# Graph attention and a 30-step feed-forward scan: VectorE forms x1 + 1, statistics are joined, row sums come from a column of ones

### Which function is being tuned?

```python
# 64 graphs of 256 nodes, 256 channels, 4 heads of 64; adj holds 0 or 1 (1 with probability 1/64)
h  = layernorm(x)                        # no gain, no bias
Wh = (h @ W).reshape(B, N, 4, 64)
s_src, s_dst = Wh . a_src, Wh . a_dst
e  = leaky_relu(s_src[:, :, None] + s_dst[:, None], 0.2)
e  = where(adj != 0, e, -inf)
alpha = nan_to_num(softmax(e, axis=2))   # a row without an edge gives 0
x1 = x + elu(alpha @ Wh)
z  = layernorm(x1)
repeat 30 times:
    z = z + 0.01 * tanh(z); z = z * sigmoid(z)
    z = layernorm(z, ln_w, ln_b) @ ffn_W.T + ffn_b
return x1 + z
```

### What does the change do?

- The mask step takes negated scores (scale -1, minimum), so that the accumulated value is the negated maximum; one operation gives `nmx`. The leaky ReLU works on negated scores with a minimum, and the exponential has scale -1.
- `wh` is kept with 65 columns for each head, the last one a 1.0 written once; the attended product then carries the row sum in that column. ScalarE's exponential no longer accumulates. VectorE takes the reciprocal from PSUM, and one operation multiplies product, edge flag and reciprocal.
- VectorE forms x1 + 1 with two operations, min(exp(att), 1) + xres and max(att, 0) + that; GpSimd's two additions, VectorE's clamp and ScalarE's ReLU go. The 1 is taken from the constant added later.
- One bn_stats on the two tiles interleaved replaces two bn_stats and two aggregations; its third output is used as a sum of squares, with factors of C put into epsilon and gain.

```diff
-                    V.tensor_scalar(rnorm[:, s % 4], rcp[:, s % 2], has_edge[:, s % NB:s % NB + 1], None,
-                                    ALU.mult).then_inc(s_rn, 1)
...
                     for h in range(HEADS):
                         last = V.tensor_tensor_reduce(out=em[:, s % ER, h],
                                                       in0=ps_e[:, h // 2, (h % 2) * N:(h % 2 + 1) * N],
-                                                      in1=mask[:, s % NB], scale=1.0, scalar=-3e38,
-                                                      op0=ALU.add, op1=ALU.max, accum_out=mx[:, r, h:h + 1])
+                                                      in1=mask[:, s % NB], scale=-1.0, scalar=3e38,
+                                                      op0=ALU.add, op1=ALU.min, accum_out=neg_mx[:, r, h:h + 1])
...
-                    dve.wait_ge(s_rn, h0 + s + 1)
+                    freed(dve, s_att, h0 + s - 3)
+                    V.reciprocal(rcp[:, s % 4], ps_o[:, :, DH]).then_inc(s_rcp, 1)
+                    dve.wait_ge(s_rcp, h0 + s + 1)
                     freed(dve, s_x1, g0 + s // NB - GBODY + 1)
-                    V.tensor_tensor(att[:, g4, i].rearrange("p (h d) -> p h d", h=HEADS),
-                                    ps_o[:, i * C:(i + 1) * C].rearrange("p (h d) -> p h d", h=HEADS),
-                                    rnorm[:, s % 4].unsqueeze(2).to_broadcast([P, HEADS, DH]),
-                                    ALU.mult).then_inc(s_att, 1)
+                    V.scalar_tensor_tensor(att[:, g4, i].rearrange("p (h d) -> p h d", h=HEADS),
+                                           ps_o[:, :, 0:DH],
+                                           has_edge[:, i:i + 1],
+                                           rcp[:, s % 4].unsqueeze(2).to_broadcast([P, HEADS, DH]),
+                                           ALU.mult, ALU.mult).then_inc(s_att, 1)
...
-                    V.scalar_tensor_tensor(mxl[:, r], mx[:, r], SLOPE, mx[:, r], ALU.mult,
-                                           ALU.max).then_inc(s_mxl, 1)
-                    V.scalar_tensor_tensor(e_rows, e_rows, SLOPE, e_rows, ALU.mult, ALU.max).then_inc(s_l, 1)
-                    dve.wait_ge(s_mxl, h0 + s + 1)
                     freed(dve, s_exp, h0 + s - 1)
-                    V.tensor_scalar(nmx[:, r], mxl[:, r], -1.0, None, ALU.mult).then_inc(s_nmx, 1)
+                    V.scalar_tensor_tensor(nmx[:, r], neg_mx[:, r], SLOPE, neg_mx[:, r], ALU.mult,
+                                           ALU.min).then_inc(s_nmx, 1)
+                    V.scalar_tensor_tensor(e_rows, e_rows, SLOPE, e_rows, ALU.mult, ALU.min).then_inc(s_l, 1)
...
                         last = nc.scalar.activation(em[:, s % ER, h], em[:, s % ER, h], ACT.Exp,
-                                                    bias=nmx[:, r, h:h + 1],
-                                                    accum_out=rs[:, s % 4, h:h + 1])
+                                                    bias=nmx[:, r, h:h + 1], scale=-1.0)
...
-                    nc.scalar.activation(wh[:, g % GBODY], ps_wh[:, :, 0:C], ACT.Copy)
+                    nc.scalar.activation(wh[:, g % GBODY, :, :, 0:DH],
+                                         ps_wh[:, :, 0:C].rearrange("p i (h d) -> p i h d", h=HEADS), ACT.Copy)
...
-                    nc.scalar.activation(neg[:, r], att[:, g % GBODY], ACT.Exp)
-                    nc.scalar.activation(att[:, g % GBODY], att[:, g % GBODY], ACT.Relu).then_inc(s_ex, 1)
+                    nc.scalar.activation(neg[:, r], att[:, g % GBODY], ACT.Exp).then_inc(s_ex, 1)
...
-                    V.tensor_scalar(neg[:, r], neg[:, r], 1.0, -1.0, ALU.min, ALU.add).then_inc(s_neg, 1)
...
-                    nc.gpsimd.tensor_tensor(xres[:, r], xres[:, r], neg[:, r], ALU.add).then_inc(s_el, 1)
...
-                    nc.gpsimd.tensor_tensor(xres[:, r], xres[:, r], att[:, g % GBODY], ALU.add).then_inc(s_x1, 1)
...
+                    V.scalar_tensor_tensor(xres[:, r], neg[:, r], 1.0, xres[:, r], ALU.min,
+                                           ALU.add).then_inc(s_el, 1)
+                    dve.wait_ge(s_el, g0 + g + 1)
+                    V.scalar_tensor_tensor(xres[:, r], att[:, g % GBODY], 0.0, xres[:, r], ALU.max,
+                                           ALU.add).then_inc(s_x1, 1)
...
-                    for i in range(NB):
-                        last = V.bn_stats(x_st[:, r, i], xres[:, r, i])
-                    last.then_inc(s_xbn, 1)
...
-                        last = V.bn_aggr(x_mv2[:, r, i], x_st[:, r, i])
...
+                    V.bn_stats(x_st[:, r].rearrange("p i s -> p (i s)"),
+                               xres[:, r].rearrange("p i c -> p c i")).then_inc(s_xbn, 1)
...
+                    V.bn_stats(g_st[:, r].rearrange("p i s -> p (i s)"),
+                               xin[:, r].rearrange("p i c -> p c i")).then_inc(s_gbn, 1)
...
-                            last = nc.tensor.matmul(ps_o[:, i * C + h * DH:i * C + (h + 1) * DH],
-                                                    ets[:, r, h, jb], wh[:, g4, jb, h * DH:(h + 1) * DH],
+                            last = nc.tensor.matmul(ps_o[:, h],
+                                                    ets[:, r, h, jb], wh[:, g4, jb, h],
                                                     start=(jb == 0), stop=(jb == NB - 1))
```

### What does the profiler show before the change?

One profiled execution on the slowest core, in us unless ns is written; L12 is line 12 of the kernel. 1 busy time (PEld: TensorE's weight loads), 2 busy tenths in 40 slices (PEclk: granted clock), 3 DMA queues, 4 the chain that ended last, 5 costly groups with the idle time before them and its releaser, 6 DMA issues.

```text
span 4478.3 us, 106719 instructions
## 1 busy us (share of the span) xinstructions
PE 4338.5 (97%) x36300; PEld 4242.8 (95%) x36300; DVE 4315.8 (96%) x9305; ACT 3758.0 (84%) x5762; POOL 3568.8 (80%) x2592
## 2 busy tenths in 40 slices
PE   7999997999999999999999999999999999999999
PEld 6888886899999999999999999999999999999999
DVE  7999997899999998999999989999999899999999
ACT  6888887888888888888888888888888888888887
POOL 2444444899888888998888889988888799888887
PEclk9999997999999999999999999999999999999999
DMA  2222222100000002000000020000000100000001
GB/s 63 66 68 70 70 70 91 39 0 0 0 0 0 0 0 75 0 0 0 0 0 0 0 75 0 0 0 0 0 0 0 38 0 0 0 0 0 0 0 38
DMA packets 87709, 85.56 MB, mean 19 GB/s; under 512 B 4721, under 2 KB 87537, under 8 KB 87665
## 3 DMA queue, kind: packets, MB, share of 16 engines
q1 hardware_dynamic: 87664, 85.08, 6.0%
HBM read 51.51 MB, written 33.55 MB: 19 GB/s over the span
## 4 chain that ended last, share of the span: by engine, by line
PE 84%; DVE 7%; issue 5%; ACT 3%; DVEq 0%; DMA 0%; POOL 0%; SPq 0%; ACTq 0%; POOLq 0%
PE ps L502 57%; PE ps L520 18%; PE ps L533 3%; DVE x_sb L721 2%; PE ps L449 2%; ACT state L611 1%; PE ps L484 1%; ACT g_hi L625 1%; DVE x_st L782 1%; PE ps L437 1%; DVE x_sb L743 1%; DVE g_st L791 1%; PE ps L426 0%; DVE nmx L746 0%; DVE mxl L741 0%
## 5 line engine op out<-in xcount | busy, mean ns | idle before, releaser
L377 POOL TENSOR_TENSOR state<-state,th 128x1024 f32<-128x1024 f32 x960 | 2290.7, 2408 | 58.2 <-ACT th L648 58.2
L502 PE MATMUL ps<-w_hi,g_hi 128*128 128x256 f32 x7680 | 2217.0, 289 | 0.0
L502 PE MATMUL ps<-w_lo,g_hi 128*128 128x256 f32 x7680 | 2132.2, 278 | 0.0
L502 PE MATMUL ps<-w_hi,g_lo 128*128 128x256 f32 x7680 | 2128.4, 277 | 0.0
L847 DVE SCALAR_TENSOR_TENSOR state<-ps,rstd,c_bc 128x256 f32<-128x256 f32 x3712 | 1539.8, 477 | 52.0 <-PE ps L502 19.5
L625 ACT ACTIVATE g_hi<-ps 128x1024 fp32r<-128x1024 f32 x960 | 988.5, 1030 | 559.4 <-PE ps L520 559.4
L502 PEld LDWEIGHTS ps<-w_lo,g_hi 128*128 128x128 f32 x7680 | 1447.3, 188 | 0.0
L502 PEld LDWEIGHTS ps<-w_hi,g_hi 128*128 128x128 f32 x7680 | 1445.7, 188 | 0.1
L502 PEld LDWEIGHTS ps<-w_hi,g_lo 128*128 128x128 f32 x7680 | 1443.8, 188 | 0.0
L837 DVE BATCH_NORM_STATS2 st<-state 128x6 f32<-128x512 f32 x1920 | 1271.3, 704 | 14.9 <-ACT state L630 14.9
L520 PE MATMUL ps<-ident,state 128*128 128x128 f32 x7680 | 997.3, 273 | 27.4 <-ACT state L630 27.4
(11 more groups left out here) (84 smaller groups left out, 2909.0 us busy)
## 6 DMA issues: line engine op xcount, KB each, us to landing
xin<-in_x SPq DMA_DIRECT2D x64, 256.0 KB, 2.7
xres<-in_x SPq DMA_DIRECT2D x64, 256.0 KB, 2.6
x_scratch<-xres SPq DMA_DIRECT2D x64, 256.0 KB, 2.2
x_sb<-x_scratch SPq DMA_DIRECT2D x32, 512.0 KB, 8.7
out<-x_sb SPq DMA_DIRECT2D x32, 512.0 KB, 2.9
gw<-in_L_gnn_W SPq DMA_DIRECT2D x1, 256.0 KB, 2.8
a_bc<-in_L_gnn_a SPq DMA_DIRECT2D x1, 256.0 KB, 4.1
adj_i<-in_adj SPq DMA_DIRECT2D x1, 256.0 KB, 4.3
```

What stands on the lines that cost most here:

```text
L377: nc.gpsimd.tensor_tensor(state[:, j], state[:, j], th[:, j % TR], ALU.add).then_inc(f_u, 1)
L502: last = nc.tensor.matmul(ps[:, q + t // 2, t % 2 * C:(t % 2 + 1) * C], g[:, r, t, c], w[:, c], start=(n == 0), stop=(n == len(parts) - 1))
```

### How long did it take before?

| | |
|---|---|
| device time, median of 3 | 4477.55 us (4477.11 to 4486.31) |
| profiled execution, its own time | 4480.06 us |
| its span | 4478.3 us |
| PE, DVE, ACT, POOL busy over the span | 97%, 96%, 84%, 80% |
| granted TensorE clock, 100 to 650 us / 740 us to the end | 0.92 / 0.99 |

### What was predicted before the run?

VectorE's queue was taken to pace the attention stage, with TensorE close after the change. From 11.36 to about 10.1 us over 64 graphs saves 81 us, setup adds one or two: 4397 us, range 4367 to 4425.

### Faster or slower?

Change in run time: -2.1%.

The changed kernel takes 4381.22 us (median of 4 runs, 4379.38 to 4384.24) against 4477.33 us (4470.86 to 4486.31): ratio 0.9787, 95% interval 0.9774 to 0.9799, 96 us less. The profiled execution took 4384.24 us with a span of 4382.2 us.

A forecast was written before the change was run, and what follows sets the result against it.

The forecast's parts named there:

- The sum of VectorE's work: Attention stage, per graph: about 3.1 us leave VectorE's queue and 1.7 us are added, from 11.05 to about 9.7 us.
- TensorE's floor: Attention stage: TensorE idles only 1.49 of 11.17 us in the traced graph, so its own need is 9.7 us.
- the allowance on top: Attention stage: with both engines near 9.7 us, and some 0.1 us per half of product waits, about 10.1 us per graph.
- The danger that was named: Attended product: 65 columns run half slower, TensorE needs 2 us more per graph, kernel 4500 us; slower given 0.04.

### Why was the prediction right, and where it was off?

**Main cause.** Before, VectorE set the pace of the attention stage, and much of its time was no work: in 31 of 35 graphs traced, one of the two leaky ReLUs took about 2.3 us instead of 1.22 beside a GpSimd addition that had started 0.02 to 0.07 us earlier, and in each graph one of the two tiny `rnorm` operations took 0.8 to 0.9 instead of 0.2 us beside the other addition. By the mean durations that is 1.6 us per graph of 11.36. With only these additions cut to one column, and every VectorE instruction kept, the kernel took 4390 instead of 4475 us, 85 of the 96 us that the change brought. The prediction named GpSimd's additions as what made the leaky ReLU long, and that held: its mean fell from 1705 to 1218 ns.

The Trainium skill, SBUF — State Buffer, section "Who interferes with whom", says that VectorE and GpSimd share one pair of ports as an exclusive lock, which a VectorE operation with two SBUF inputs, or a tensor_scalar in its two-port mode, can contend for. The traces agree, operation by operation: the leaky ReLU (two SBUF inputs) grew by 1.11 us beside an addition of 1.27 us and `rnorm`, a tensor_scalar, by 0.6 to 0.7 us, while the statistics (one input; 702 against 696 ns) and the mask operation (one input in PSUM; 420 against 415 ns) hardly changed. In which mode `rnorm` ran, no trace shows.

**The sum of VectorE's work.** Forecast: from 11.05 to 9.7 us busy per graph. Measured: 9.60. The two new operations of 512 columns that form x1 + 1 were taken at 0.64 us each from half of the leaky ReLU and cost 0.68 and 0.69; the attended product in its three-operand form was taken at 477 ns and cost 484; the waits on its own results were taken at 0.3 us and show as 0.16 us of idle time per graph (5.1 us in front of the scaled product and 1.5 us in front of the second x1 operation, over 41 graphs). Hold-up apart, the change took nothing off VectorE: with the additions cut to one column and all its old instructions VectorE is busy 9.4 us per graph, in the changed kernel 9.60.

**TensorE's floor** (the time that a graph takes when TensorE never waits). Forecast 9.7 us per graph, from a graph in which it idled 1.49 of 11.17 us. The two kernels in which it has no gap, the changed one with x1 on GpSimd and the changed one with less statistics, run at 9.6 us per graph.

**The step that was off** is the allowance on top: 10.1 us per graph, because both engines would be close, and because the attended product would wait for a reciprocal and a slower read of its bank. The graph takes 9.76 us, 0.16 more than VectorE's busy time. The wait behind the reciprocal does not show: TensorE's waits in the changed kernel are up to 0.3 us for the masked scores, and the product follows its scores with no gap. The attention stage thus became 105 us shorter and not 81. The profiled execution gives 9 of these back in feed-forward code, though another kernel with that same code needed 9 us less for it; why is open. By the medians the kernel gained 96 us where 81 were forecast, so it is luck that the total came nearer to the forecast than the attention stage did.

**What sets the pace now.** VectorE, by a little. With 0.89 us of TensorE work per graph left out the changed kernel took the same time, 4380.8 us, and its attention stage did not shrink; with 0.51 us of VectorE work left out it took 11 us less, 4369.8 (5 us of them in the attention stage of the profiled executions, the rest unexplained), and then TensorE had no gap. The forecast that both end up within a few tenths of a microsecond was right.

**Not additive.** That VectorE's own sum is what counts didn't hold for the x1 part alone: moved to VectorE in the kernel before, it brought 20 us where the same sum gave 44. VectorE's busy time fell by 0.6 us per graph as forecast, but its idle gaps grew from 0.3 to 0.7 us, mostly before the mask step and for a reason that is open. And the x1 part was not needed for the gain: with all other parts of the change in place and x1 still on GpSimd the kernel took 4373.4 us, at least as fast. There one addition runs beside the statistics and the mask, the other after the leaky ReLU, and GpSimd is the one that waits. Moving x1 to VectorE removes the hold-up for certain but costs VectorE about 0.95 us per graph (1.38 us come, 0.43 us of clamp go). With the other parts of the change alone there was no hold-up either: `rnorm` is gone, and the leaky ReLU ran at 1219 ns. Which of those parts shifted GpSimd's work was not isolated. The prediction priced only the first way.

**The danger that was named**, products with 65 columns at offsets of 260 bytes, did not come: 16 of them take 1.97 us against 2.00 us with 64 columns.

**ScalarE.** The prediction set it aside as not the limit. That is true at 11.36 us per graph, but in the kernel before with GpSimd's additions cut ScalarE is busy 389 of 400 us, with all its accumulator reads; in the changed kernel it is busy 355 of 400 us. Whether this relief is a part of the 11 us between the savings of those two kernels (85 and 96 us) was not tested alone.

### What carries over to other kernels?

Compare the longest and the shortest duration of one and the same VectorE instruction: if it has two values, look at what GpSimd runs at the longer one, and cost the hold-up before counting instructions. A measured hold-up depends on which operations meet and on which of the two gets through first, so it may also vanish when GpSimd's work shifts beside VectorE operations that it does not lengthen (here the statistics and the mask), which leaves VectorE the time. When two engines come within a few per cent of each other, take out a little work from each in turn: only the one whose removal moves the time sets the pace.

### What was not expected of the hardware?

Who is held up can turn with almost nothing in the timeline. In the kernel before, GpSimd's addition at 302.36 us started 0.02 us ahead of the leaky ReLU, and the leaky ReLU took 2.33 us. Four graphs later the addition was ahead by the same 0.02 us:

```profile
347.11 2.36 POOL L320 TENSOR_TENSOR xres<-xres,state 128x512 f32<-128x512 f32 x1 [0.15 <-issue]
347.13 1.22 DVE L743 SCALAR_TENSOR_TENSOR x_sb<-x_sb 128x1024 f32<-128x1024 f32 x1
```

At 302 us VectorE lost 1.11 us, at 347 us GpSimd lost 1.09 us (2.36 instead of 1.27). From 150 to 550 us VectorE lost in 31 graphs and GpSimd in 4. With x1 given back to GpSimd in the changed kernel, an operation on 2 columns started 0.02 us ahead of the leaky ReLU too, and there GpSimd lost each time (1253 instead of 197 ns on average). So the start times in a trace do not tell who will wait.

TensorE's clock before was granted at half, 1.2 GHz, in short stretches; each engine's busy time in one such stretch and in the one ahead of it:

```profile
137.00:143.80 6.80, 6.80 (x27) 5.78 (x27) 6.80 (x23) 5.25 (x16) 3.74 (x6) 0.52 0.15 42
112.00:134.00 22.00, 21.69 (x168) 19.66 (x168) 21.55 (x78) 20.17 (x60) 9.75 (x15) 1.00 0.17 49
```

TensorE had waited 1.45 us just before, until VectorE had read the scores of the half before; then the same 16 instructions of the attended product took 3.10 instead of 2.00 us:

```profile
136.01 0.73 PE L437 MATMUL ps<-rh,lr 16*128 16x256 f32 x4 [1.45 <-DVE mx L721]
136.67 3.10 PE L449 MATMUL ps<-state 128*128 128x64 f32 x16
```

VectorE was busy through all of it, and from 150 to 550 us it idled only 11 of 400 us, so most of this was paid out of TensorE's idle time. In the changed kernel the clock stays at 1.00 from 100 to 600 us. The Trainium skill, TensorE: Matmul & The Clock Gate, part 1, says that the clock is set by how busy the engine has been recently; the order of wait and fall at 136 us agrees. Such a wait alone did not decide it: of 19 waits of 1.2 to 1.5 us between 100 and 600 us, 12 were followed by an attended product of 2.4 to 3.7 us, and 7, the one at 307.58 us among them, by one of 2.00 us.
